# A new order inside an attention head: queries two heads ahead, transposes last, weight units paired anew

## The chip, the cores and the metric

The kernel runs on the 8 cores of one Trainium2 chip. Each core takes two of the 16 sequences and runs the same program; nothing passes between the cores. The metric is the device time of the slowest core, in microseconds, as the median of several executions.

## The reference, cut to what matters

A recurrent block comes first, then a block with two cross-attentions and an MLP. Only the two attentions are touched. Each has 16 heads of 128 and reads the same context, with the query `h` from a layer norm:

```python
qh = (q_in @ wq + bq).reshape(b, q_len, H, K)
kh = (kv_in @ wk + bk).reshape(b, t, H, K)
vh = (kv_in @ wv + bv).reshape(b, t, H, K)
# one more key and value row, bias_k and bias_v, is appended
logits = jnp.einsum('bqhk,bthk->bhqt', qh, kh) / scale
weights = jax.nn.softmax(logits, axis=-1)
ctx = jnp.einsum('bhqt,bthk->bqhk', weights, vh).reshape(b, q_len, H * K)
return ctx @ wo + bo
```

## The kernel before, in words

All large products run as three matmuls on a high and a low part (`hi*hi + hi*lo + lo*hi`), so every operand exists twice. ScalarE or VectorE rounds a value into its high part, and VectorE (GpSimd for weights) subtracts to get the low part.

The heads of an attention run one after another. Heads are numbered through both attentions, 0 to 31; `turn(0)`, `turn(1)` and `turn(2)` stand before, between and behind the attentions and hold the layer norms. For a head g the work is, by name of the helper:

- TensorE: `query` (12 matmuls), `score` (6), `turn_probs` (2 transposes of the probabilities), `context` (4), `output` (12, added into sums that stay open in PSUM for the whole attention). In most heads there is also a `key` (12) or a `value` (13) of a later head: keys in even heads, values in odd ones.
- ScalarE: `query_high`, `exponent` (exponentials of the scores), `prob_high`, `context_part`, `context_high`, `key_high` and `value_high`.
- VectorE: `query_low`, `maximum` (row maximum and its negation), `normalise` (denominators, reciprocal, multiply), `prob_low`, `add_context`, `context_low`, `key_low` and `value_low`.

Each engine runs its instructions in the written order, and `head(g)` of each engine's program sets that order by hand. Semaphores order the engines against each other. The query bank, the score bank, the bank of transposed probabilities and the context bank exist once; queries, probabilities and contexts in SBUF exist twice, by `g % 2`. TensorE's order before is:

```python
        def head(g):
            query(g)
            if g % H:
                turn_probs(g - 1)
            else:
                open_sums(g // H)
            if g % H >= 2:
                output(g - 2)
            score(g)
            if g % H:
                context(g - 1)
```

Weights come as 96 units of two 128x512 pieces each, in a ring of ten slots. One DMA loads a unit into `raw`. ScalarE copies its first piece into `w_hi` and VectorE its second (`split_high_act`, `split_high_dve`), and GpSimd subtracts for both pieces of `w_lo` (`split_low`), 192 subtracts in all. `split_steps` says in which step a unit is copied, two heads ahead of its first use as a rule. A unit for an attention head holds a `q` piece (for `query`) and an `o` piece (for `output`) of one head, and its slot is free when that head's `output` is done.

## Time and profile before

| | |
|---|---|
| median of 3 runs | 549.98 us (548.88 to 550.95) |
| the profiled execution's own time | 548.72 us |
| its span on the slowest core, core 0 | 546.9 us |
| spans of the other cores | 542.6 to 545.6 us |
| TensorE matmul busy | 486.1 us, 89% |
| TensorE weight loads busy | 426.2 us, 78% |
| VectorE busy | 387.2 us, 71% |
| ScalarE busy | 230.0 us, 42% |
| GpSimd busy | 312.8 us, 57% |
| chain that ended last | TensorE 58%, VectorE 28%, issue 8%, ScalarE 5% |

The span runs from the first to the last instruction of a core; the device time lies 1.8 us above it. A busy share is an average over stages. The chain follows the work that ended last back to the start, at each step to what released it. In the first attention the heads run from about 244 to 347 us, in the second from about 372 to 472 us.

### The profile page before, as it was taken

To read this page: it belongs to the slowest core of one execution; us is meant where nothing else is said; L and a number is where in the kernel's file an instruction comes from. 1 tells how busy PE (TensorE), PEld (TensorE's weight loads), DVE (VectorE), ACT (ScalarE), POOL (GpSimd) and SP (SyncE) were. 2 spreads that over 40 slices of the span, in tenths; PEclk is the share of its full clock that TensorE was granted. 3 is DMA by queue.
4 is the path that set the end of the run, shared out by engine and by line. 5 is a ranking of instruction groups with operands and counts; after the bars stand their busy time and mean duration, and the time that the engine had idled before them with its cause. 6 is when DMAs were issued, how large, how long until landed. Compare 5 with 4: busy or idle time off the path is not lost.

```text
span 546.9 us, 8882 instructions; the slowest of 8 cores (542.6 to 546.9 us)
## 1 busy us (share of the span) xinstructions
PE 486.1 (89%) x3210; PEld 426.2 (78%) x3210; DVE 387.2 (71%) x794; ACT 230.0 (42%) x617; POOL 312.8 (57%) x267
## 2 busy tenths in 40 slices
PE   8799949999998767987999998878999999678996
PEld 6469936666687767977999898767989999658996
DVE  4697989999676798556676767754767676536662
ACT  3634700000344335255456555435555455326451
POOL 0184948888558288305564757821566664307992
PEclk9859969999989788999999999997999999868999
DMA  8962420000132242332252433330424262412501
GB/s 213 333 233 77 155 77 2 1 1 1 40 110 83 82 149 78 111 121 78 78 188 85 153 114 119 117 138 16 124 108 152 80 183 88 153 40 66 167 0 40
DMA packets 16506, 56.80 MB, mean 104 GB/s; under 512 B 2256, under 2 KB 2512, under 8 KB 16336
## 3 DMA queue, kind: packets, MB, share of 16 engines
q1 hardware_dynamic: 16464, 56.24, 31.4%
q8 instruction: 26, 0.43, 0.3%
q14 instruction: 16, 0.13, 0.1%
HBM read 55.71 MB, written 0.52 MB: 103 GB/s over the span
## 4 chain that ended last, share of the span: by engine, by line
PE 58%; DVE 28%; issue 8%; ACT 5%; DMA 1%; DVEq 0%; SPq 0%; ACTq 0%
PE psum L1377 13%; PE psum L1318 8%; PE psum L341 7%; PE psum L323 7%; DVE w_hi L245 5%; PE psum L1331 4%; PE psum L877 4%; DVE a_neg_max L1208 2%; DVE psum L776 2%; PE psum L1348 2%; PE psum L906 2%; PE psum L1404 1%; PE psum L1409 1%; PE psum L338 1%; PE psum L1358 1%
## 5 line engine op out<-in xcount | busy, mean ns | idle before, releaser
L234 POOL TENSOR_TENSOR w_lo<-raw,w_hi 128x512 fp32r<-128x512 f32 x192 | 263.1, 1400 | 205.1 <-ACT w_hi L240 189.2
L245 DVE CAST w_hi<-raw 128x512 fp32r<-128x512 f32 x96 | 73.2, 793 | 3.4 <-DMA raw<-in_weights 3.4
L1318 PE MATMUL psum<-a_h_hi,w_hi 128*128 128x256 f32 x192 | 56.0, 292 | 7.2 <-DVE a_h_lo L248 7.1
L1377 PE MATMUL psum<-a_c_hi,w_hi 128*128 128x256 f32 x192 | 57.3, 299 | 2.8 <-DVE a_c_lo L252 2.6
L240 ACT ACTIVATE w_hi<-raw 128x512 fp32r<-128x512 f32 x96 | 55.6, 622 | 1.3 <-DMA raw<-in_weights 1.3
L1377 PE MATMUL psum<-a_c_hi,w_lo 128*128 128x256 f32 x192 | 55.1, 287 | 0.0
L1377 PE MATMUL psum<-a_c_lo,w_hi 128*128 128x256 f32 x192 | 54.9, 286 | 0.0
L1318 PE MATMUL psum<-a_h_hi,w_lo 128*128 128x256 f32 x192 | 54.7, 285 | 0.0
L1318 PE MATMUL psum<-a_h_lo,w_hi 128*128 128x256 f32 x192 | 54.7, 285 | 0.0
L1318 PEld LDWEIGHTS psum<-a_h_hi,w_hi 128*128 128x128 f32 x192 | 37.3, 194 | 8.8 <-issue 6.4
L1127 ACT ACTIVATE a_c_part<-psum,cols 128x256 f32<-128x256 f32 x32 | 15.2, 474 | 64.2 <-PE psum L1360 64.2
L1377 PEld LDWEIGHTS psum<-a_c_hi,w_hi 128*128 128x128 f32 x192 | 37.1, 193 | 6.2 <-issue 3.2
L323 PE MATMUL psum<-kv_hi,w_hi 128*128 128x256 f32 x128 | 40.2, 314 | 0.4 <-DVE k_lo L248 0.4
L341 PE MATMUL psum<-w_hi,kv_hi 128*128 128x256 f32 x128 | 40.1, 313 | 0.0
L323 PE MATMUL psum<-kv_lo,w_hi 128*128 128x256 f32 x128 | 37.7, 295 | 0.0
L323 PE MATMUL psum<-kv_hi,w_lo 128*128 128x256 f32 x128 | 37.7, 294 | 0.0
L1318 PEld LDWEIGHTS psum<-a_h_lo,w_hi 128*128 128x128 f32 x192 | 37.4, 195 | 0.0
L1377 PEld LDWEIGHTS psum<-a_c_lo,w_hi 128*128 128x128 f32 x192 | 37.2, 194 | 0.0
L1377 PEld LDWEIGHTS psum<-a_c_hi,w_lo 128*128 128x128 f32 x192 | 37.2, 194 | 0.0
L1318 PEld LDWEIGHTS psum<-a_h_hi,w_lo 128*128 128x128 f32 x192 | 37.1, 193 | 0.0
L341 PE MATMUL psum<-w_lo,kv_hi 128*128 128x256 f32 x128 | 36.7, 287 | 0.0
L341 PE MATMUL psum<-w_hi,kv_lo 128*128 128x256 f32 x128 | 36.7, 286 | 0.0
(195 smaller groups left out, 1371.8 us busy)
## 6 DMA issues: line engine op xcount, KB each, us to landing
raw<-in_weights SPq DMA_DIRECT2D x96, 512.0 KB, 4.1
r_sel_r<-in_sel_r SPq DMA_DIRECT2D x1, 1024.0 KB, 21.4
x<-in_x SPq DMA_DIRECT2D x1, 512.0 KB, 3.6
r_m<-in_sel_v SPq DMA_DIRECT2D x1, 512.0 KB, 7.1
r_k_t<-in_sel_v SPq DMA_DIRECT2D x1, 512.0 KB, 8.2
r_gate<-in_ctx SPq DMA_DIRECT2D x1, 512.0 KB, 11.7
r_state<-in_state SPq DMA_DIRECT2D x1, 512.0 KB, 20.6
out<-x SPq DMA_DIRECT2D x2, 256.0 KB, 2.1
```

The costliest lines, as they stand in the source:

```text
L234: nc.gpsimd.tensor_tensor(w_piece(n, 1, piece), raw_piece(n, piece), w_piece(n, 0, piece).bitcast(F32), ALU.subtract).then_inc(w_lo, 1)
L240: nc.scalar.activation(w_piece(n, 0, 0), raw_piece(n, 0), ACT.Copy).then_inc(w_hi[0], 1)
L245: nc.vector.tensor_copy(w_piece(n, 0, 1), raw_piece(n, 1)).then_inc(w_hi[1], 1)
L323: mm = nc.tensor.matmul(K_B, wp[a][:, off + c * P:off + c * P + P], kv[b][:, c, :], start=c == 0 and i == 0, stop=c == C - 1 and i == len( ...
L341: mm = nc.tensor.matmul(V_B, kv[b][:, c, s * L:s * L + L], wp[a][:, c * 2 * K:c * 2 * K + 2 * K], start=False, stop=c == C - 1 and i == le ...
L776: nc.vector.tensor_tensor(inflow[:, n % FLOW_RING, :, 1:L], seqs(k_t, c)[:, :, 0:L - 1], SPREAD_B[n % 2].rearrange("p (b t) -> p b t", b=G ...
L877: mm = nc.tensor.matmul(dst, wp[a][:, off:off + P], room[b][:, kc, :], start=kc == 0 and i == 0, stop=kc == C - 1 and i == len(PARTS) - 1)
L906: mm = nc.tensor.matmul(BA[c], mix2[DM * f:DM * f + DM, c * P:c * P + P], th[DM * f:DM * f + DM, :], start=True, stop=True)
L1127: nc.scalar.activation(s.by_sequence(c_part[g % 2][:, :]), CTX_B[:, :, 1, :], ACT.Identity, bias=v_gone[:, g:g + 1]).then_inc(c_biased, 1)
L1318: mm = nc.tensor.matmul(dst, wp[a][:, off + c * P:off + c * P + P], src[b][:, c, :], start=c == 0 and i == 0, stop=c == C - 1 and i == len ...
L1331: mm = nc.tensor.matmul(dst[:, b * L:b * L + L], left(one, b), right[two][:, b * L:b * L + L], start=i == 0, stop=i == len(PARTS) - 1)
L1377: mm = nc.tensor.matmul(out_bank(c), wp[a][:, PIECE + c * P:PIECE + c * P + P], src[b][:, :], start=False, stop=last and c % 2 == 1 and i ...
```

## The change

In `head(g)` of TensorE, scores come first, then the query of head g+2, key, context of head g-1, value, output of head g-2, and the transposes of head g itself at the end. The first head of an attention makes two queries ahead of its scores. ScalarE and VectorE follow with an order of their own. `turn(n)` loses the transposes and the high and low probabilities of the last head, which now stand in that head.

```diff
 # scalar
         def head(g):
-            query_high(g)
-            if g % H:
-                prob_high(g - 1)
-                context_part(g - 1)
+            if g % H == 0:
+                query_high(g)
+                query_high(g + 1)
             exponent(g)
-            if g % H:
-                context_high(g - 1)
+            if g % H + 2 < H:
+                query_high(g + 2)
             for u in keys_made("head", g):
                 s.key_high(act, u)
+            if g % H:
+                context_part(g - 1)
+                context_high(g - 1)
             for u in values_made("head", g):
                 s.value_high(act, u)
             s.split_high_act(act, "head", g)
+            prob_high(g)
 # vector
         def head(g):
-            query_low(g)
-            if g % H:
-                prob_low(g - 1)
+            if g % H == 0:
+                query_low(g)
+                query_low(g + 1)
             maximum(g)
             s.split_high_dve(dve, "head", g)
+            normalise(g)
+            if g % H + 2 < H:
+                query_low(g + 2)
+            for u in keys_made("head", g):
+                s.key_low(dve, u)
             if g % H:
                 add_context(g - 1)
-            normalise(g)
-            if g % H:
                 context_low(g - 1)
-            for u in keys_made("head", g):
-                s.key_low(dve, u)
             for u in values_made("head", g):
                 s.value_low(dve, u)
+            prob_low(g)
 # tensor
         def head(g):
-            query(g)
+            if g % H == 0:
+                query(g)
+                open_sums(g // H)
+                query(g + 1)
+            score(g)
+            if g % H + 2 < H:
+                query(g + 2)
+            for u in keys_made("head", g):
+                s.key(pe, u)
             if g % H:
-                turn_probs(g - 1)
-            else:
-                open_sums(g // H)
+                context(g - 1)
+            for u in values_made("head", g):
+                s.value(pe, u)
             if g % H >= 2:
                 output(g - 2)
-            score(g)
-            if g % H:
-                context(g - 1)
-            for u in keys_made("head", g):
-                s.key(pe, u)
-            for u in values_made("head", g):
-                s.value(pe, u)
+            turn_probs(g)
```

The weight units follow the new order of use. A unit holds the query piece of head g+2 and the output piece of head g-2; the first two units of an attention hold two queries each, the last two hold two outputs each.

```diff
+def head_unit(a, i):
+
+    g, end = a * H, a * H + H
+    if i < 2:
+        return [("q", g + 2 * i), ("q", g + 2 * i + 1)]
+    if i < H - 2:
+        return [("q", g + i + 2), ("o", g + i - 2)]
+    i -= H - 2
+    return [("o", end - 4 + 2 * i), ("o", end - 3 + 2 * i)]
...
             elif kind == "qo":
-                eng.wait_ge(o_mm, m + 1)
+                what, g = HEAD_PIECES[m][1]
+                eng.wait_ge(q_mm if what == "q" else o_mm, g + 1)
```

`split_steps` then places the copies of the units. Copies per head in the first attention, heads 0 to 15: before 2, 2, 1, 1, 2, 2, 1, 1, 2, 2, 1, 1, 2, 2, 2, 2 and two in `turn(1)`; changed 2, 2, 1, 1, 2, 2, 1, 1, 2, 2, 1, 1, 2, 1, 3, 3 and one in `turn(1)`. From head 16 on they are 1, 1, 2, 2, 1, 1, 2, 2 and so on in both; head 29 copies none in the changed kernel, and head 30 one. The unit with the queries of heads 2 and 3 is copied in the step `fv`, at the end of the recurrent block.

VectorE in head 5, from its maximum to the next head's, before (`a_c_sum` and `a_c_lo` belong to the context of head 4, `v_lo` to a value, `a_q_lo` to the query of head 6, and `a_p` to the probabilities of head 5):

```order
L1204 TENSOR_REDUCE a_row_max<-psum 128x2
L1208 TENSOR_SCALAR a_neg_max<-a_row_max 128x2
L245 CAST w_hi<-raw 128x512 x2
L1229 TENSOR_TENSOR a_c_sum<-psum,a_c_part 128x256
L1214 TENSOR_TENSOR a_denom<-a_row_sum,a_bias_exp 128x2
L1217 RECIPROCAL a_inv<-a_denom 128x2
L1219 TENSOR_TENSOR a_prob<-a_prob,a_inv 128x256
L252 TENSOR_TENSOR a_c_lo<-a_c_sum,a_c_hi 128x256
L252 TENSOR_TENSOR v_lo<-psum,v_hi 128x256
L248 SCALAR_TENSOR_TENSOR a_q_lo<-psum,cols,a_q_hi 128x256
L252 TENSOR_TENSOR a_p<-psum,a_p 128x2x128
```

The same stretch of VectorE in the changed kernel (`a_q_lo` is now of head 7):

```order
L1232 TENSOR_REDUCE a_row_max<-psum 128x2
L1236 TENSOR_SCALAR a_neg_max<-a_row_max 128x2
L271 CAST w_hi<-raw 128x512 x2
L1242 TENSOR_TENSOR a_denom<-a_row_sum,a_bias_exp 128x2
L1245 RECIPROCAL a_inv<-a_denom 128x2
L1247 TENSOR_TENSOR a_prob<-a_prob,a_inv 128x256
L274 SCALAR_TENSOR_TENSOR a_q_lo<-psum,cols,a_q_hi 128x256
L1257 TENSOR_TENSOR a_c_sum<-psum,a_c_part 128x256
L278 TENSOR_TENSOR a_c_lo<-a_c_sum,a_c_hi 128x256
L278 TENSOR_TENSOR v_lo<-psum,v_hi 128x256
L278 TENSOR_TENSOR a_p<-psum,a_p 128x2x128
```

The sum of the previous context has moved from ahead of the denominators to behind the query's low part.

ScalarE in head 5 before, from the high part of its query to the weight copies (`a_p` is of head 4, as are `a_c_part` and `a_c_hi`):

```order
L1107 ACTIVATE a_q_hi<-psum,cols 128x256
L1123 ACTIVATE a_p<-psum 128x2x128
L1127 ACTIVATE a_c_part<-psum,cols 128x256
L1115 ACTIVATE a_prob,a_row_sum<-psum,a_neg_max 128x128 x2
L1117 ACTIVATE a_bias_exp<-a_neg_max 128x2
L1134 ACTIVATE a_c_hi<-a_c_sum 128x256
L294 ACTIVATE v_hi<-psum 128x256
L240 ACTIVATE w_hi<-raw 128x512 x2
```

ScalarE in head 5 in the changed kernel, from its exponentials to the end of the head (`a_q_hi` is of head 7, `a_p` of head 5):

```order
L1141 ACTIVATE a_prob,a_row_sum<-psum,a_neg_max 128x128 x2
L1143 ACTIVATE a_bias_exp<-a_neg_max 128x2
L1133 ACTIVATE a_q_hi<-psum,cols 128x256
L1153 ACTIVATE a_c_part<-psum,cols 128x256
L1160 ACTIVATE a_c_hi<-a_c_sum 128x256
L320 ACTIVATE v_hi<-psum 128x256
L266 ACTIVATE w_hi<-raw 128x512 x2
L1149 ACTIVATE a_p<-psum 128x2x128
```

The high part of the probabilities still comes behind the weight copies, now of the same head's, and the context's part has moved behind the exponentials.

TensorE around the transposes of a head, before (the last matmuls of a query, the transposes, the first of an output):

```order
L1318 MATMUL psum<-a_h_lo,w_hi 128x256
L1318 MATMUL psum<-a_h_hi,w_lo 128x256
L1348 MATMUL psum<-const,a_prob 128x128 x2
L1377 MATMUL psum<-a_c_hi,w_hi 128x256
L1377 MATMUL psum<-a_c_lo,w_hi 128x256
```

In the changed kernel (the last matmuls of an output, the transposes, the first of the next head's scores):

```order
L1407 MATMUL psum<-a_c_lo,w_hi 128x256
L1407 MATMUL psum<-a_c_hi,w_lo 128x256
L1378 MATMUL psum<-const,a_prob 128x128 x2
L1361 MATMUL psum<-k_hi,a_q_hi 128x128
L1361 MATMUL psum<-k_lo,a_q_hi 128x128
```

The transposes have moved from between query and output to between output and scores.

## Rows read from the trace of the kernel before

**Rows 1.** Chain that ended last, 258 to 304 us: start us, us, what.

```profile
264.65 1.42 PE psum L1377 x12
270.73 1.42 PE psum L1377 x12
276.35 1.42 PE psum L1377 x12
...
301.43 1.42 PE psum L1377 x12
```

**Rows 2.** Waits, 257 to 345 us: engine line <- releaser: us, times, longest.

```profile
PE psum L1348 <- DVE a_prob L1219: 5.1, 7, 2.3
```

**Rows 3.** Timeline of VectorE, heads 7 and 8: start us, us, engine, line, operation.

```profile
292.27 0.17 DVE L1208 TENSOR_SCALAR a_neg_max<-a_row_max 128x2 f32<-128x2 f32 x1
...
293.57 0.16 DVE L1214 TENSOR_TENSOR a_denom<-a_row_sum,a_bias_exp 128x2 f32<-128x2 f32 x1 [0.37 <-ACT a_bias_exp L1117]
...
293.96 0.43 DVE L1219 TENSOR_TENSOR a_prob<-a_prob,a_inv 128x256 f32<-128x256 f32 x1
...
296.13 0.48 DVE L248 SCALAR_TENSOR_TENSOR a_q_lo<-psum,cols,a_q_hi 128x256 fp32r<-128x256 f32 x1 [1.07 <-ACT a_q_hi L1107]
296.53 0.41 DVE L252 TENSOR_TENSOR a_p<-psum,a_p 128x256 fp32r<-128x256 f32 x1
```

**Rows 4.** Timeline of VectorE and GpSimd, heads 5 and 6 and `turn(1)`.

```profile
278.88 0.75 DVE L1208 TENSOR_SCALAR a_neg_max<-a_row_max 128x2 f32<-128x2 f32 x1
279.57 1.54 POOL L234 TENSOR_TENSOR w_lo<-raw,w_hi 128x512 fp32r<-128x512 f32 x1
279.88 1.51 DVE L245 CAST w_hi<-raw 128x512 fp32r<-128x512 f32 x1
...
287.81 0.54 DVE L1214 TENSOR_TENSOR a_denom<-a_row_sum,a_bias_exp 128x2 f32<-128x2 f32 x1 [0.30 <-ACT a_bias_exp L1117]
...
352.12 1.35 DVE L252 TENSOR_TENSOR a_c_lo<-a_c_sum,a_c_hi 128x256 fp32r<-128x256 f32 x1 [0.48 <-ACT a_c_hi L1134]
```

**Rows 5.** Timeline of ScalarE and GpSimd, end of head 8.

```profile
299.54 0.42 ACT L1134 ACTIVATE a_c_hi<-a_c_sum 128x256 fp32r<-128x256 f32 x1
299.87 0.46 ACT L287 ACTIVATE k_hi<-psum,k_bias 128x256 fp32r<-128x256 f32 x1
300.22 1.14 ACT L240 ACTIVATE w_hi<-raw 128x512 fp32r<-128x512 f32 x2
300.92 5.27 POOL L234 TENSOR_TENSOR w_lo<-raw,w_hi 128x512 fp32r<-128x512 f32 x4 [3.20 <-ACT w_hi L240]
301.26 0.46 ACT L1107 ACTIVATE a_q_hi<-psum,cols 128x256 fp32r<-128x256 f32 x1
301.62 0.38 ACT L1123 ACTIVATE a_p<-psum 128x256 fp32r<-128x256 f32 x1
```

**Rows 6.** Timeline of VectorE: maxima of heads 0, 15, 17, 29 and 31.

```profile
245.77 0.42 DVE L1204 TENSOR_REDUCE a_row_max<-psum 128x2 f32<-128x256 f32 x1 [0.98 <-PE psum L1331]
...
342.82 0.42 DVE L1204 TENSOR_REDUCE a_row_max<-psum 128x2 f32<-128x256 f32 x1 [0.65 <-PE psum L1331]
...
380.91 0.42 DVE L1204 TENSOR_REDUCE a_row_max<-psum 128x2 f32<-128x256 f32 x1 [0.65 <-PE psum L1331]
...
456.14 0.42 DVE L1204 TENSOR_REDUCE a_row_max<-psum 128x2 f32<-128x256 f32 x1 [1.34 <-PE psum L1331]
...
469.76 0.42 DVE L1204 TENSOR_REDUCE a_row_max<-psum 128x2 f32<-128x256 f32 x1 [0.94 <-PE psum L1331]
```

**Rows 7.** Timeline of TensorE, last transposes and contexts of the attentions.

```profile
347.18 0.44 PE L1348 MATMUL psum<-const,a_prob 128*128 128x128 f32 x2 [2.00 <-DVE a_prob L1219]
...
349.98 0.39 PE L1358 MATMUL psum<-a_p,v_hi 128*128 128x256 f32 x1 [0.71 <-DVE a_p L252]
...
472.40 0.44 PE L1348 MATMUL psum<-const,a_prob 128*128 128x128 f32 x2 [2.21 <-DVE a_prob L1219]
```

**Rows 8.** Busy time by window: us, PE, PEld, DVE, ACT, POOL, granted clock, DMA share, GB/s.

```profile
256.80:260.40 3.60, 3.59 (x20) 3.39 (x20) 1.10 (x3) 1.35 (x4) 3.33 (x3) 0.65 0.00 0
```

More of the change, by code:

```diff
@@ L80, with pieces_used @@
 STEP_AT = {name: n for n, (name, *_) in enumerate(STEPS)}
+def head_unit(a, i):
[6 more added lines that the diff above has]
+    return [("o", end - 4 + 2 * i), ("o", end - 3 + 2 * i)]
+HEAD_PIECES = [head_unit(a, i) for a in range(ATT) for i in range(H)]
+PIECE_AT = {what: (n, side) for n, both in enumerate(HEAD_PIECES) for side, what in enumerate(both)}
+def pieces_used(kind, number):
+    if kind == "turn" and number:
+        return [("o", number * H - 2), ("o", number * H - 1)]
+    if kind != "head":
+        return []
+    i = number % H
+    used = [("q", number), ("q", number + 1)] if i == 0 else []
+    used += [("q", number + 2)] if i + 2 < H else []
+    return used + ([("o", number - 2)] if i >= 2 else [])
 def weight_units():
@@ L87, in weight_units @@
         used = []
-        if kind == "head":
-            used.append(("qo", number))
+        for what in pieces_used(kind, number):
+            used.append(("qo", PIECE_AT[what][0]))
         if kind == "mlp":
@@ L98, in weight_units @@
             last[unit] = n
-            if kind == "head" and unit[0] == "qo":
-                last[unit] = min(n + 2, STEP_AT[("turn", number // H + 1)])
-            elif kind == "mlp":
+            if kind == "mlp":
                 last[unit] = n + 1
@@ L124, in split_steps @@
             step = max(step, min(free + late, first - 1), free)
-        assert step <= first - (unit[0] in ("qo", "mlp")) and STEPS[step][0][0] != "recur"
+        assert step <= first - (unit[0] in ("qo", "mlp")) and STEPS[step][0][0] != "recur", (unit, step, first)
         at.setdefault(STEPS[step][0], []).append(n)
@@ L193, in weights_and_keys @@
     v_mm, v_hi, v_lo = sem("v_mm"), sem("v_hi"), sem("v_lo")
-    s_mm, ctx_mm, o_mm, f2_mm = sem("s_mm"), sem("ctx_mm"), sem("o_mm"), sem("f2_mm")
+    q_mm, s_mm, ctx_mm, o_mm, f2_mm = sem("q_mm"), sem("s_mm"), sem("ctx_mm"), sem("o_mm"), sem("f2_mm")
     proj_mm, wo_mm, fk_mm, fr_mm, fv_mm = sem("proj_mm"), sem("wo_mm"), sem("fk_mm"), sem("fr_mm"), sem("fv_mm")
@@ L355, in weights_and_keys @@
                   o_mm=o_mm, parts=parts, place_keys=place_keys, prepare_biases=prepare_biases, proj_mm=proj_mm,
-                  q_bias=q_bias, s_mm=s_mm, sel_ready=sel_ready, split_high_act=split_high_act,
+                  q_bias=q_bias, q_mm=q_mm, s_mm=s_mm, sel_ready=sel_ready, split_high_act=split_high_act,
                   split_high_dve=split_high_dve, split_low=split_low, v_bias_lo=v_bias_lo, v_gone=v_gone, v_lo=v_lo,
@@ L1079, in attention_programs @@
     h_hi, h_lo = sem("h_hi"), sem("h_lo")
-    q_mm, q_hi, q_lo = sem("q_mm"), sem("q_hi"), sem("q_lo")
+    q_mm, q_hi, q_lo = s.q_mm, sem("q_hi"), sem("q_lo")
     k_lo, v_lo = s.k_lo, s.v_lo
@@ L1144, in turn @@
             if n:
-                prob_high(n * H - 1)
                 kv_high(behind_probs)
@@ L1250, in turn @@
             if n:
-                prob_low(n * H - 1)
                 kv_low(behind_probs)
@@ L1322, in query @@
         def query(g):
-            s.wait_weights(pe, ("qo", g), 0)
+            n, side = PIECE_AT[("q", g)]
+            s.wait_weights(pe, ("qo", n), side)
             if g:
                 pe.wait_ge(q_lo, g)
-            product(Q_B, ("qo", g), 0, h, g // H if g % H == 0 else None).then_inc(q_mm, 1)
+            product(Q_B, ("qo", n), side * PIECE, h, g // H if g % H == 0 else None).then_inc(q_mm, 1)
         def by_sequence(dst, left, right):
@@ L1371, in open_sums, with add_product @@
                                  start=True, stop=False)
-        def add_product(unit, src, last):
-            wp = s.parts(unit)
+        def add_product(unit, side, src, last):
+            wp, off = s.parts(unit), side * PIECE
             for c in range(C):
                 for i, (a, b) in enumerate(PARTS):
-                    mm = nc.tensor.matmul(out_bank(c), wp[a][:, PIECE + c * P:PIECE + c * P + P], src[b][:, :],
+                    mm = nc.tensor.matmul(out_bank(c), wp[a][:, off + c * P:off + c * P + P], src[b][:, :],
                                           start=False, stop=last and c % 2 == 1 and i == len(PARTS) - 1)
@@ L1381, in output @@
         def output(g):
-            s.wait_weights(pe, ("qo", g), 1)
+            n, side = PIECE_AT[("o", g)]
+            s.wait_weights(pe, ("qo", n), side)
             pe.wait_ge(c_lo, g + 1)
-            add_product(("qo", g), c_s[g % 2], g % H == H - 1).then_inc(o_mm, 1)
+            add_product(("qo", n), side, c_s[g % 2], g % H == H - 1).then_inc(o_mm, 1)
         def make_keys(heads):
@@ L1393, in turn @@
             if n:
-                turn_probs(n * H - 1)
                 output(n * H - 2)
@@ L1443, in tensor @@
                 pe.wait_ge(g_lo, j)
-                add_product(("mlp", j - 1), c_s[(j - 1) % 2], j == FC).then_inc(f2_mm, 1)
+                add_product(("mlp", j - 1), 1, c_s[(j - 1) % 2], j == FC).then_inc(f2_mm, 1)
     return bundle("Programs", sync=sync, gpsimd=gpsimd, scalar=scalar, vector=vector, tensor=tensor)
@@ L1561, in unit @@
             return v_w[n]
-        parts = {"r": lambda: rec_w[n][2 * half:2 * half + 2], "qo": lambda: (q_w[n], o_w[n]),
+        parts = {"r": lambda: rec_w[n][2 * half:2 * half + 2],
+                 "qo": lambda: [(q_w if what == "q" else o_w)[g] for what, g in HEAD_PIECES[n]],
                  "k": lambda: (k_w[2 * n], k_w[2 * n + 1]), "mlp": lambda: (fc1[n], fc2[n])}
```

## The prediction, made before the changed kernel ran

> **What bounds the kernel now.** I read the chain of waits first, then TensorE's waits in the heads, then one head at a time in the timelines of VectorE, ScalarE and GpSimd. In the chain, the projection of the contexts (`output`, twelve matmuls) comes once a head, so its starts give the heads' pitch [rows 1]. Two heads without a wait take 6.08 (with a value product) and 5.62 (with a key product) us, so four heads of TensorE's work alone need 2 x (6.08 + 5.62) = 23.4 us. The four heads from 276.35 to 301.43 take 25.08. The 1.7 us between are waits of the transposes for the normalised probabilities; in the heads of the first attention the transposes wait 5.1 us in 7 places [rows 2]. So TensorE bounds the heads, with small gaps.
>
> The softmax of a head runs over VectorE and ScalarE, and GpSimd gets in its way. With GpSimd idle the negated maximum takes 0.17 us, and the denominators start 1.3 us after it (ScalarE's exponentials lie between) [rows 3]. With a `w_lo` subtract running, the same small operation took 0.75 us, the denominators 0.54 where they take 0.16, a second weight copy 1.51, and the subtraction of a context's low part 1.35 [rows 3, 4]. Each of them ended just after a subtract did. A subtract whose turn falls in a VectorE copy is held too: 1.54 us [rows 4], against 1.3 where four took 5.27 [rows 5].
>
> **The change, part by part.** The matmuls, the copies and the bytes stay the same in number. What changes is the order.
>
> *TensorE.* The transposes of head g get the query of g+2, a key or value, the context of g-1 and the output of g-2 as cover behind the scores. That is at least 12 + 12 + 4 + 12 matmuls, some 4.8 us at 0.118 (12 in 1.42, [rows 1]). Taken alone it would end the waits: 25.1 less 23.4 is 1.7 us for four heads. Some 24 heads take part, so about 10 us.
>
> *VectorE and ScalarE.* Here the order closes a ring. Before, the sum of the previous context stood ahead of the normalisation, and ScalarE's high part of it right behind the exponentials. Now the sum stands behind the normalisation, `query_low` and `key_low`. ScalarE is in program order: `context_high` waits for that sum, behind it come the value's high part, the weight copies, and last `prob_high`. VectorE's `prob_low` waits for `prob_high`, and the next head's maximum is queued behind `prob_low`. So one head's maximum to the next one's is a single serial chain, whatever TensorE does.
>
> I add it up from the start of the maximum. The maximum takes 0.42, so the negation is issued at 0.46. GpSimd starts 0.70 after the first weight copy does (300.92 against 300.22), a copy on ScalarE is 0.52 (two from 300.22 to 301.26), `prob_high` 0.38 [rows 5], and `prob_low` holds VectorE for 0.4 [rows 3]. So where the head before copied one unit, its first of two subtracts ends 0.66 after the maximum's start. Where it copied two, four subtracts run, and the negation, just missing the end of the first, waits for the second at 1.4. Then, in the order of the ring: denominators to multiply 0.39, multiply 0.35, `query_low` and `key_low` 0.4 each, sum and its hop 0.45, `context_high` 0.33 (0.6 with a value's high part behind it), copies 0.52 each, `prob_high` and `prob_low` 0.8 [rows 3, 5].
>
> - One unit before, one now, value: release at 0.66. The second subtract, held by the copy (1.54), ends at 2.2, and the denominators wait for it. Multiply 2.6, `query_low` 2.95, sum 3.35, `context_high` 3.8, copy 4.4, next maximum 5.6.
> - One before, two now, key: the second copy comes after that subtract, 2.5. Multiply 2.8, sum 3.95, copies 4.7, next maximum 6.5.
> - Two before, two now, value: release 1.4, third subtract 2.9, second copy 3.2, fourth subtract 4.4, and only then the denominators. Multiply 4.8, sum 5.55, copies 6.6, next maximum 8.3.
> - Two before, one now, key: release 1.4, denominators after the third subtract at 2.9, multiply after the fourth at 4.25, sum 5.3, copy 6.1, next maximum 7.4.
>
> Four heads: 5.6 + 6.5 + 8.3 + 7.4 = 27.8 us. This is over the 23.4 of TensorE, so the ring becomes the bound, and four heads cost 27.8 - 25.1 = 2.7 more than now. Had GpSimd been idle throughout, the four kinds would have their denominators at 1.6, from there the same steps, and sum to about 21.5: TensorE would stay the bound.
>
> One of these terms has no row: no multiply of the probabilities stands under a running subtract in this trace. Unhindered it takes 0.43 [rows 3]. The nearest blocked row is the context's low part, with the same shape and two inputs in SBUF, at 1.35 [rows 4]. I take the blocked value, because the multiply reads two SBUF tensors as that row does. If it is not blocked, the last kind takes 6.1, four heads 26.5, and the sum below is about 8 us less. The Trainium skill, SBUF — State Buffer, in its section on the two separate sides of SBUF, says that VectorE and GpSimd share a pair of ports under an exclusive lock, taken for a whole instruction also by a VectorE operation with two SBUF inputs. By that rule the multiply waits, which gives 27.8 for four heads rather than 26.5.
>
> *Weight units.* Each head copies as many units as before, except at the end of the first attention: heads 13, 14 and 15 now copy 1, 3 and 3. The second unit of queries moves into `fv`; there its copies stand next to others, ScalarE and VectorE are ahead of TensorE's keys, and I give it 0. If that cover is wrong, it is one copy, 0.6 us.
>
> **The sum.** Starts of the maxima in the trace [rows 6]; "now" means the changed kernel.
>
> - Attention one, first to last maximum: 342.82 - 245.77 = 97.05 before. Now the first comes 1.4 later (the second head's query is ahead of it). Head 0 takes 7.4: 0.5 until `query_low(1)` frees the bank, 37 matmuls (4.4) and their start-up 0.4, then the value's high part, two copies and the probabilities 2.1. Head 1 takes 8.0 (third kind without a value), head 2 7.4, heads 3 to 10 two rounds of 27.8, heads 11 to 14 5.6, 6.5, 7.3 and 7.0. With the 1.4 it is 106.1: +9.0.
> - The last head: 349.98 - 342.82 = 7.2 from its maximum to its context before [rows 6, 7]. Now three copies meet six subtracts: the multiply starts at 6.8, the sum at 7.1, three copies until 9.7, `prob_low` ends 10.5. +3.4.
> - Attention two: the second query stands in front of the first scores and the ring of the first head, with no subtract running, gives most of that back: +0.8. From 380.91 to 456.14 twelve heads took 75.2; three rounds are 83.3: +8.1. Heads 29 and 30 have no subtracts running or no query left: 11.2 against 13.6, -2.4. Before the last transposes TensorE waits 2.21 [rows 7]; the output of head 29 (1.4) now stands there: -1.4.
>
> Together 9.0 + 3.4 + 0.8 + 8.1 - 2.4 - 1.4 = +17.5. The profiled execution took 548.72, so 566.2; its time is 1.3 under the median of the runs, 549.98, so I predict 567.
>
> **Rivals.** Half a per cent, 2.7 us, is about what a measurement of this kernel can tell from no change.
>
> - *TensorE stays the bound, faster.* The new cover works and the ring slips under it. That needs the four heads' ring to fall under 23.4, which it does if the subtracts mostly miss the softmax. For it: the idle ring is 21.5. Against it: the subtracts follow the copies, and the maximum follows them by 1.3 to 1.9 us in every head, so they meet by construction. It would give 1.7 x 6 = 10 less, and some 2 at the ends: 537. Chance 0.12.
> - *The ring closes, but blocking is only what the rows show now* (negation 0.75, second copy 1.51, nothing else, [rows 4]). Four heads then take 25.8, +0.7 a round, about +4, and +3 at the last head: 556. Chance 0.15.
> - *No change.* The gains in cover and the ring cancel, 549. Chance 0.07.
> - *The ring is longer still.* In two of the four kinds the negation is issued only 0.2 ahead of a subtract's end; if it misses, each loses 1.25, 2.5 a round, +15: 582. Or the granted clock falls: after the wait of 2.3 early in attention one [rows 2] it is 0.65 for 3.6 us [rows 8], and the ring makes TensorE wait up to 1.9 in one head of four; 1.5 a round is +9. Chance 0.12.
>
> **How the numbers follow.** The ring as summed has 0.54, with a range of its own of 558 to 576 (the unblocked multiply below, half of the missed subtract above). Slower holds 0.54 + 0.15 + 0.12 = 0.81, no change 0.07, faster 0.12. The range of 8 in 10 leaves out the faster case and the upper half of the last one: 552 to 581.
>
> **What would show it.** Right: the transposes wait for `a_prob` more, not less; the maximum waits no longer for the scores but follows `prob_low` back to back; pitches of the maxima repeat as about 5.6, 6.5, 8.3, 7.4; a multiply of over 1 us stands beside a `w_lo`. The first query waits vanish from the second head's scores. Wrong: if the transposes wait nowhere in the middle heads, the ring was not closed, and the cover won. If the ring is there with pitches near 25.8 for four, the blocking was mis-sized. If `w_lo` appears among TensorE's releasers, the units were the trouble, which I do not expect.

## The result, and the profile after

| | kernel before | changed kernel |
|---|---|---|
| time, median of the runs | 549.68 us | 567.0 us |
| ratio to before | 1 | 1.031, 95% interval 1.028 to 1.034 |
| profiled execution: own time, span | 548.72, 546.9 us | 567.61, 565.8 us |
| share of the chain that ended last: TensorE, VectorE, ScalarE | 58, 28, 5% | 45, 34, 11% |
| four heads in the middle of an attention | 25.1 us | 27.0 to 28.0 us |

The changed kernel is 3.1% slower. Line numbers below are the changed kernel's: maximum L1232, negation L1236, weight copies L266 (ScalarE) and L271 (VectorE), denominators L1242, multiply L1247, subtract L260, transposes L1378.

First one whole head on VectorE, head 19, which copies two units behind a head that copied two (a row is its start, its time, the engine and line, the operation; in brackets the idle time ahead and what ended it):

```profile
406.70 0.41 DVE L1232 TENSOR_REDUCE a_row_max<-psum 128x2 f32<-128x256 f32 x1
407.15 1.01 DVE L1236 TENSOR_SCALAR a_neg_max<-a_row_max 128x2 f32<-128x2 f32 x1
408.07 0.41 DVE L271 CAST w_hi<-raw 128x512 fp32r<-128x512 f32 x1
408.41 1.51 DVE L271 CAST w_hi<-raw 128x512 fp32r<-128x512 f32 x1
409.84 1.24 DVE L1242 TENSOR_TENSOR a_denom<-a_row_sum,a_bias_exp 128x2 f32<-128x2 f32 x1
...
411.32 0.42 DVE L1247 TENSOR_TENSOR a_prob<-a_prob,a_inv 128x256 f32<-128x256 f32 x1
...
412.05 0.41 DVE L1257 TENSOR_TENSOR a_c_sum<-psum,a_c_part 128x256 f32<-128x256 f32 x1
...
414.54 0.42 DVE L278 TENSOR_TENSOR a_p<-psum,a_p 128x256 fp32r<-128x256 f32 x1 [0.83 <-ACT a_p L1149]
414.88 0.41 DVE L1232 TENSOR_REDUCE a_row_max<-psum 128x2 f32<-128x256 f32 x1
```

The same stretch on GpSimd:

```profile
405.63 1.27 POOL L260 TENSOR_TENSOR w_lo<-raw,w_hi 128x512 fp32r<-128x512 f32 x1 [3.19 <-ACT w_hi L266]
406.86 1.27 POOL L260 TENSOR_TENSOR w_lo<-raw,w_hi 128x512 fp32r<-128x512 f32 x1
408.10 1.54 POOL L260 TENSOR_TENSOR w_lo<-raw,w_hi 128x512 fp32r<-128x512 f32 x1
409.60 1.47 POOL L260 TENSOR_TENSOR w_lo<-raw,w_hi 128x512 fp32r<-128x512 f32 x1
```

And on ScalarE, from the exponentials to the probabilities' high part:

```profile
408.19 0.37 ACT L1141 ACTIVATE a_prob<-psum,a_neg_max 128x128 f32<-128x128 f32 x1 [1.86 <-DVE a_neg_max L1236]
...
412.50 0.42 ACT L1160 ACTIVATE a_c_hi<-a_c_sum 128x256 fp32r<-128x256 f32 x1 [2.67 <-DVE a_c_sum L1257]
412.83 0.37 ACT L320 ACTIVATE v_hi<-psum 128x256 fp32r<-128x256 f32 x1
413.09 0.62 ACT L266 ACTIVATE w_hi<-raw 128x512 fp32r<-128x512 f32 x1
413.61 0.62 ACT L266 ACTIVATE w_hi<-raw 128x512 fp32r<-128x512 f32 x1
414.13 0.38 ACT L1149 ACTIVATE a_p<-psum 128x256 fp32r<-128x256 f32 x1
```

Read the three together. The negation takes 1.01 and the denominators 1.24, where with GpSimd idle they take 0.17 and 0.16 [rows 3], and the second cast takes 1.51 where the first one takes 0.41. The negation and the denominators end as a subtract does (at 408.13 and 411.07), the cast 0.3 behind one (409.64). The maximum at 406.70, which reads PSUM, stands beside the first subtract and keeps its 0.41. ScalarE then waits 2.67 for the sum, copies two units, and only then makes the probabilities' high part; `prob_low` waits for it, and the next maximum follows without a wait. The ring is closed, 8.18 us long.

One head later, a multiply under a subtract, the case that had no row before (VectorE and GpSimd):

```profile
417.31 0.52 DVE L1242 TENSOR_TENSOR a_denom<-a_row_sum,a_bias_exp 128x2 f32<-128x2 f32 x1 [0.64 <-ACT a_bias_exp L1143]
417.78 1.26 POOL L260 TENSOR_TENSOR w_lo<-raw,w_hi 128x512 fp32r<-128x512 f32 x1
417.87 0.17 DVE L1245 RECIPROCAL a_inv<-a_denom 128x2 f32<-128x2 f32 x1
418.07 1.25 DVE L1247 TENSOR_TENSOR a_prob<-a_prob,a_inv 128x256 f32<-128x256 f32 x1
```

It takes 1.25 and not 0.43 [rows 3], and ends at 419.32, 0.28 behind the subtract. The Trainium skill, SBUF — State Buffer, in its section on the two separate sides of SBUF, has a VectorE operation with two inputs in SBUF and a GpSimd operation that reads SBUF take a shared pair of ports in turn, each for its whole instruction; the trace agrees. Not every operation on SBUF is held: the reciprocal, with one input, takes its 0.17 beside the same subtract.

Starts of the maxima that answer to [rows 6], heads 0, 15, 16, 17, 18, 21, 29 and 31 (19 and 20 stand above); from 17 on the pitches are 5.52, 6.48, 8.18 and 7.18, 27.36 together:

```profile
249.93 0.41 DVE L1232 TENSOR_REDUCE a_row_max<-psum 128x2 f32<-128x256 f32 x1
...
353.62 0.42 DVE L1232 TENSOR_REDUCE a_row_max<-psum 128x2 f32<-128x256 f32 x1
...
389.72 0.41 DVE L1232 TENSOR_REDUCE a_row_max<-psum 128x2 f32<-128x256 f32 x1
...
394.70 0.41 DVE L1232 TENSOR_REDUCE a_row_max<-psum 128x2 f32<-128x256 f32 x1
...
400.22 0.41 DVE L1232 TENSOR_REDUCE a_row_max<-psum 128x2 f32<-128x256 f32 x1
...
422.06 0.41 DVE L1232 TENSOR_REDUCE a_row_max<-psum 128x2 f32<-128x256 f32 x1
...
477.83 0.41 DVE L1232 TENSOR_REDUCE a_row_max<-psum 128x2 f32<-128x256 f32 x1
...
489.10 0.41 DVE L1232 TENSOR_REDUCE a_row_max<-psum 128x2 f32<-128x256 f32 x1
```

TensorE's waits in the first attention (257 to 345 us, as in [rows 2]): what was 5.1 us in 7 places is now

```profile
PE psum L1378 <- DVE a_prob L1247: 9.7, 6, 4.2
```

Of this 4.2 falls in head 1 (2.3 before); the other five places make 5.5, where six made 2.8. The longer cover stands behind the scores, and the transposes wait longer nevertheless: what they wait for has moved further. Heads 17 to 20 as busy time by window, from maximum to maximum (columns as in [rows 8]); TensorE is busy for 23.88 of 27.36 us:

```profile
394.70:422.06 27.36, 23.88 (x186) 22.48 (x185) 21.36 (x48) 13.67 (x46) 16.26 (x13) 0.98 0.33 116
```

The waits have a follow-up. The transposes in the fourth kind of head (6, 10, 20, 24 and 28) all wait 1.7. Behind three of these waits the granted clock falls from 1.00 (2.4 GHz) to 0.50 (1.2 GHz); the query there takes 2.3 to 2.7 us in place of 1.48, and the next transposes are late for ScalarE. Behind the other two it stays at 1.00. The query after such a wait (the granted clock is third from the end):

```profile
420.27:422.57 2.30, 2.30 (x14) 2.30 (x14) 1.42 (x5) 1.21 (x3) 1.08 (x1) 0.60 0.06 23
```

The wait ahead of it, on TensorE:

```profile
419.38 0.33 PE L1378 MATMUL psum<-const,a_prob 128*128 128x128 f32 x1 [1.74 <-DVE a_prob L1247]
```

And ScalarE's `prob_high` behind the next transposes:

```profile
427.39 0.39 ACT L1149 ACTIVATE a_p<-psum 128x256 fp32r<-128x256 f32 x1 [0.50 <-PE psum L1378]
```

In such rounds (heads 7, 21 and 25) the first kind has a pitch of 6.1 to 6.2 and not 5.5, and four heads take 27.9 to 28.0.

### The profile page after: what moved, and what is told of

Read it like the earlier page. It is cut to its first block, busy times and chain, and to the rows that moved or that the text cites. A ratio compares the mean times of both kernels' runs of the same rounds, so it can differ in the third digit from the quotient of the medians.

```text
span 565.8 us, 8882 instructions; the slowest of 8 cores (559.5 to 565.8 us)
## 1 busy us (share of the span) xinstructions
PE 490.1 (87%) x3210; PEld 431.2 (76%) x3210; DVE 411.8 (73%) x794; ACT 229.9 (41%) x617; POOL 315.4 (56%) x267
## 4 chain that ended last, share of the span: by engine, by line
PE 45%; DVE 34%; ACT 11%; issue 9%; DMA 1%; DVEq 0%; ACTq 0%; SPq 0%
PE psum L1347 8%; PE psum L1407 7%; PE psum L367 6%; PE psum L349 5%; DVE w_hi L271 5%; ACT w_hi L266 4%; PE psum L903 4%; DVE a_neg_max L1236 3%; DVE a_prob L1247 3%; DVE a_denom L1242 2%; DVE psum L802 2%; DVE a_p L278 2%; PE psum L932 2%; PE psum L1434 1%; PE psum L1439 1%
## 5 line engine op out<-in xcount | busy, mean ns | idle before, releaser
L260 POOL TENSOR_TENSOR w_lo<-raw,w_hi 128x512 fp32r<-128x512 f32 x192 | 265.7, 1414 | 221.5 <-ACT w_hi L266 205.6
L271 DVE CAST w_hi<-raw 128x512 fp32r<-128x512 f32 x96 | 75.6, 819 | 2.2 <-DMA raw<-in_weights 2.2
L1347 PE MATMUL psum<-a_h_hi,w_hi 128*128 128x256 f32 x192 | 59.8, 312 | 9.1 <-DVE a_h_lo L274 6.9
L1407 PE MATMUL psum<-a_c_hi,w_hi 128*128 128x256 f32 x192 | 55.3, 288 | 4.7 <-DVE a_c_lo L278 4.6
L1347 PE MATMUL psum<-a_h_hi,w_lo 128*128 128x256 f32 x192 | 57.0, 297 | 0.0
L1347 PE MATMUL psum<-a_h_lo,w_hi 128*128 128x256 f32 x192 | 56.9, 296 | 0.0
L266 ACT ACTIVATE w_hi<-raw 128x512 fp32r<-128x512 f32 x96 | 55.7, 620 | 1.9 <-DMA raw<-in_weights 1.9
L1347 PEld LDWEIGHTS psum<-a_h_hi,w_hi 128*128 128x128 f32 x192 | 39.1, 204 | 12.0 <-issue 9.9
L1141 ACT ACTIVATE a_prob<-psum,a_neg_max 128x128 f32<-128x128 f32 x64 | 22.9, 363 | 46.1 <-DVE a_neg_max L1236 46.1
L1347 PEld LDWEIGHTS psum<-a_h_lo,w_hi 128*128 128x128 f32 x192 | 39.6, 206 | 0.0
L1347 PEld LDWEIGHTS psum<-a_h_hi,w_lo 128*128 128x128 f32 x192 | 39.3, 205 | 0.0
```

Of the source, the lines that this page charges most:

```text
L260: nc.gpsimd.tensor_tensor(w_piece(n, 1, piece), raw_piece(n, piece), w_piece(n, 0, piece).bitcast(F32), ALU.subtract).then_inc(w_lo, 1)
L266: nc.scalar.activation(w_piece(n, 0, 0), raw_piece(n, 0), ACT.Copy).then_inc(w_hi[0], 1)
L271: nc.vector.tensor_copy(w_piece(n, 0, 1), raw_piece(n, 1)).then_inc(w_hi[1], 1)
L1141: nc.scalar.activation(prob[b2][:, b, :], S_B[:, b * L:b * L + L], ACT.Exp, scale=SCALE, bias=neg_max[b2][:, b:b + 1], accum_out=row_sum[b ...
L1347: mm = nc.tensor.matmul(dst, wp[a][:, off + c * P:off + c * P + P], src[b][:, c, :], start=c == 0 and i == 0, stop=c == C - 1 and i == len ...
L1407: mm = nc.tensor.matmul(out_bank(c), wp[a][:, off + c * P:off + c * P + P], src[b][:, :], start=False, stop=last and c % 2 == 1 and i == l ...
```

## The experiments

Theory: the new order makes one head's maximum to the next a serial ring over VectorE and ScalarE, and GpSimd's subtracts, which follow the copies by construction, fall on its negation, casts, denominators and multiply. Rivals: the serial order is too long even without the subtracts; the copies ahead of `prob_high` are the cost; the new pairing of the units is; the transposes' place on TensorE is. Ratios are to runs of the kernel before on the same chip, whose median was 551.8 to 552.6 there.

| run | time, us | ratio (95%) | four heads, us |
|---|---|---|---|
| changed, short subtracts | 536.61 | 0.972 (0.970 to 0.975) | 23.46 |
| before, short subtracts | 534.46 | 0.969 (0.967 to 0.972) | 23.39 |
| changed, copies ahead of the sum | 550.79 | 0.998 (0.995 to 1.000) | 24.9 |
| changed, copies behind the exponentials | 546.01 | 0.987 (0.984 to 0.990) | 25.0 |
| changed, `prob_high` ahead of the copies | 567.7 | 1.028 (1.025 to 1.032) | 26.8 |
| changed, old units | 582.69 | 1.057 (1.049 to 1.064) | 23.8 to 31.0 |
| before, new units | 556.78 | 1.010 (1.004 to 1.016) | 25.1 (heads 1 to 4: 28.8) |
| changed, transposes ahead of the output | 574.99 | 1.042 (1.036 to 1.049) | 27.3 to 30.2 |
| changed, paced subtracts | 537.64 | 0.975 (0.969 to 0.980) | 23.5 |
| paced, late low part | 544.98 | 0.989 (0.985 to 0.992) | 23.5 |
| paced, late low part but at the end | 536.65 | 0.971 (0.967 to 0.976) | 23.5 |
| before, paced subtracts | 552.19 | 1.001 (0.998 to 1.004) | 25.1 |

**Short subtracts in both orders.**

```diff
-                nc.gpsimd.tensor_tensor(w_piece(n, 1, piece), raw_piece(n, piece), ...
+                cut = 8 if kind == "head" else PIECE
+                nc.gpsimd.tensor_tensor(w_piece(n, 1, piece)[:, 0:cut], raw_piece(n, piece)[:, 0:cut], ...
```

For these units the products with the low part read the high one in its place, so both kernels leave the low parts of the weights out. The changed kernel:

> The changed kernel with GpSimd's subtract cut to 8 of 512 columns for the units that are copied in the heads; the products with the low weights read the high ones there, so the output's low parts are left out, while the matmuls, copies and bytes stay. Theory (the ring is the bound because GpSimd's subtracts hold up the negation, the second cast, the denominators and the multiply): nothing is held up, the ring falls under TensorE's 23.4 us for four heads, the pitches of the maxima go from 27.0 to 27.9 for four heads to 23.4 to 24, and the time from 567 to 536 (532 to 541). Rival 1 (the serial order alone, with the sum behind the normalisation and the copies ahead of prob_high, is longer than TensorE's work): pitches stay over 25.1 for four heads, time 549 or more. Rival 2 (the pairing of the units costs it): no change to speak of, 560 or more.

The kernel before:

> The same cut of the subtracts in the kernel before (low parts of the weights left out in the same way). Theory: the transposes' waits for the probabilities shrink, since less holds up VectorE; four heads go from 25.1 towards 23.4, six rounds of it 10 us, so 538 to 543, and the changed kernel with the same cut is as fast or faster by up to 1%. Rival 1: the kernel before with the cut is faster than the changed one with the cut by 2% or more.

Measured: 536.61 and 534.46. The old order came out 4 us under the 538 to 543 expected of it, and the changed kernel is no faster than it. Four heads of the changed order, as busy time by window:

```profile
285.25:308.71 23.46, 23.46 (x196) 23.05 (x195) 15.06 (x48) 14.22 (x46) 2.17 (x12) 1.00 0.42 136
```

Four heads of the old order:

```profile
283.09:306.47 23.38, 23.38 (x196) 22.97 (x196) 14.94 (x46) 13.90 (x46) 2.18 (x12) 1.00 0.45 136
```

TensorE is busy throughout, in both. So the ring without the subtracts is short enough, the rival of the serial order falls, and so does that of the pairing (the units are the same here). And with the subtracts short the new cover buys nothing in the middle heads: the old order was held up by the same subtracts.

**Where the copies stand.**

```diff
             if g % H:
                 context_part(g - 1)
+            s.split_high_act(act, "head", g)
+            if g % H:
                 context_high(g - 1)
             for u in values_made("head", g):
                 s.value_high(act, u)
-            s.split_high_act(act, "head", g)
             prob_high(g)
```

> The changed kernel with one line moved: ScalarE's weight copies stand ahead of context_high, in the 2 us in which it waits for the sum, and no longer between the value's high part and prob_high. Theory: the copies (0.52 each) leave the ring, and the subtracts start some 2 us earlier after the maximum, so that those of a single unit end ahead of the next negation; heads behind a single unit run at TensorE's 5.85, heads behind two units still lose 1.1 to 1.5, four heads take 26 instead of 27.4, time 558 (550 to 562). Rival (blocking counts for nothing, the ring is only its own sum): four heads lose 6 copies, 3.1 us, and fall to 24.3, time 548. Rival 2 (units): no change, 567.

Measured: 550.79, ratio 0.998; pitches of four heads 8.62, 5.07, 5.33 and 5.93. The likeliest value missed by 7 us. Not both heads behind two units lose, but only the one that copies two behind two. The four together, 24.95, are 2.4 less than in the changed kernel and 1.5 above TensorE's work.

The same line right behind `exponent(g)`:

> The changed kernel with ScalarE's weight copies right behind the exponentials and no pacing of GpSimd: the paced kernel without its wait. Theory (GpSimd has to be kept out of the stretch from the negation to the multiply): the subtracts of a single unit end ahead of the next negation, but those of two units in two heads running still meet the denominators and the multiply; one head of four takes over 8, four heads 24.5 to 25.5 as with the copies ahead of the sum (24.9), time 549 (543 to 554). Rival (the place of the copies alone makes the paced kernel's gain): four heads 23.5, time 538.

Measured: 546.01; pitches 8.60, 5.34, 5.66 and 5.36, 24.96 for four heads, as the theory had it. The long head on VectorE (each row ends with a subtract or 0.3 behind one):

```profile
394.86 1.52 DVE L271 CAST w_hi<-raw 128x512 fp32r<-128x512 f32 x1
...
396.30 1.25 DVE L1242 TENSOR_TENSOR a_denom<-a_row_sum,a_bias_exp 128x2 f32<-128x2 f32 x1
...
397.79 1.25 DVE L1247 TENSOR_TENSOR a_prob<-a_prob,a_inv 128x256 f32<-128x256 f32 x1
...
400.25 1.46 DVE L278 TENSOR_TENSOR a_c_lo<-a_c_sum,a_c_hi 128x256 fp32r<-128x256 f32 x1 [0.48 <-ACT a_c_hi L1160]
```

And the copies behind `prob_high`, the two last lines of ScalarE's head exchanged:

```diff
-            s.split_high_act(act, "head", g)
             prob_high(g)
+            s.split_high_act(act, "head", g)
```

> The changed kernel with prob_high ahead of the weight copies on ScalarE. The copies leave the ring here too, but the subtracts now start at the next maximum, on top of its negation and denominators. Theory (place of the subtracts decides): what the copies give, 0.5 to 1.0 a head, the later subtracts take back; four heads stay at 27 to 28.5, time 563 to 573. Rival (the copies ahead of prob_high are the cost, blocking is not): four heads fall by 3.1 to 24.3, time 548.

Measured: 567.7, four heads 26.8. The copies have left the ring here, and little is won in four heads and nothing in the time, since the first subtract now starts with the maximum (GpSimd, then VectorE, in one head):

```profile
407.14 1.28 POOL L260 TENSOR_TENSOR w_lo<-raw,w_hi 128x512 fp32r<-128x512 f32 x1 [3.45 <-ACT w_hi L266]
...
411.61 1.25 DVE L1247 TENSOR_TENSOR a_prob<-a_prob,a_inv 128x256 f32<-128x256 f32 x1
```

So it is the place of the subtracts that counts, not the copies' own 0.52.

**The units.** The old pairing under the new order:

```diff
 def head_unit(a, i):
-    ...
+    return [("q", a * H + i), ("o", a * H + i)]
```

> The changed kernel's order in a head with the old pairing of the weight units (query and output of the same head), so only the pairing is undone. A unit then lives five heads, and the units are copied in other heads: 2, 2, 1, 1, 1, 1, 2, 2, 0, 2, 2, 2, 0, 2, 1, 1 in the first attention, four in the turn between, and in the second a pattern of 2, 0, 2. Theory (the ring of the order, lengthened by the subtracts that follow the copies): pitches go with the copies of a head and the head before, about 8.1 for 2 behind 2, 7.2 for 1 behind 2, 6.2 for 0 behind 2, 6 for 2 behind 0; three heads of 2, 0, 2 take some 20.3, 6.75 a head against 6.9 now; the last head of the first attention (one copy, not three) gives back 2 to 3; time 562 (556 to 567). Rival (the pairing costs the time): back to 550 or under.

Measured: 582.69, over by 20. The theory priced the copies and left out the weights' arrival: TensorE's weight loads now wait for the subtracts themselves (waits, 245 to 500 us; PEld is the weight load, L1341 the query, L358 a value):

```profile
PEld psum L1341 <- POOL w_lo L254: 11.2, 10, 2.5
...
PEld psum L358 <- POOL w_lo L254: 10.3, 6, 2.2
...
DVE w_hi L265 <- DMA raw<-in_weights: 8.7, 8, 2.0
```

A unit that is held for five heads frees its place in the ring of ten late, and its successor comes late: the copies wait for it (the last line, L265 is VectorE's copy; in the changed kernel no copy waits there), and many stand one head ahead of their use in place of two. Under the new order the new pairing is worth some 15 us (582.69 against 567.0; by the ratios 2.6%). Alone, in the old order:

> The kernel before with the new pairing of the weight units alone (query of head g+2 with output of head g-2), its order in a head unchanged. A unit then still lives three heads, and the copies of a head stay as they are but for heads 0, 13, 14 and the turn. Theory: the pairing is there to make room for the new order and has no effect of its own: 550 (547 to 554), the same. Rival 1 (it costs): 556 or more. Rival 2 (it gains 15 us in either order, as between the two pairings under the new order): 535 to 545.

Measured: 556.78, 1.0% slower, so the expectation missed. The middle heads keep their 25.1. Most of the loss is where the pairing puts three copies into one head, 0 and 14. Head 1 takes 10.99 in place of 8.20, and from head 15's maximum to head 16's it is 35.53 in place of 31.99; heads 13 and 14 give 1.9 back. The transposes of the heads behind the three copies wait 3.50 and 3.06 (2.33 and 2.00 before, the latter in [rows 7]; TensorE):

```profile
258.01 0.69 PE L1372 MATMUL psum<-const,a_prob 128*128 128x128 f32 x2 [3.50 <-DVE a_prob L1242]
...
349.75 0.69 PE L1372 MATMUL psum<-const,a_prob 128*128 128x128 f32 x2 [3.06 <-DVE a_prob L1242]
```

**The transposes' place.**

```diff
-            if g % H >= 2:
-                output(g - 2)
             turn_probs(g)
+            if g % H >= 2:
+                output(g - 2)
```

> The changed kernel with the transposes of head g ahead of the output of head g-2 on TensorE (transposes last is undone, the rest stays). Theory (ring on VectorE and ScalarE): in the heads behind two units the multiply ends later than the product ahead of the transposes, so their start hardly moves, and prob_high waits for the copies, not for them; pitches stay as 5.5, 6.5, 8.2, 7.2 within 0.2, time 567 (562 to 570). Rival (the place of the transposes on TensorE costs the time): 550 to 556. What could go the other way: the output behind the transposes delays the next scores in the heads where TensorE is late, up to 1.4 in one head of four.

Measured: 574.99, slower than the changed kernel and above the 562 to 570 expected. The rival falls, and the proviso at the end came true. The transposes wait 33.7 us in 17 places (245 to 500 us; 19.7 in 15 in the changed kernel):

```profile
PE psum L1378 <- DVE a_prob L1247: 33.7, 17, 4.2
```

The output comes after that wait, and the next maximum waits for its scores, which in the changed kernel it nowhere does (VectorE):

```profile
424.50 0.43 DVE L1232 TENSOR_REDUCE a_row_max<-psum 128x2 f32<-128x256 f32 x1 [0.65 <-PE psum L1361]
```

Transposes last is thus a gain within the new order; the loss of the change is not there.

**Keeping GpSimd out of the softmax.** On top of the copies behind the exponentials:

```diff
     def gpsimd(pool):
+        pending = []
         for kind, number in (name for name, *_ in STEPS[STEP_AT[("turn", 0)]:]):
-            s.split_low(pool, kind, number)
+            pending += [(n, piece) for n in SPLIT_AT.get((kind, number), ()) for piece in range(2)]
+            if kind == "head":
+                pool.wait_ge(probs, number + 1)
+            count = 3 if kind == "head" and number % H < H - 2 else len(pending)
+            s.subtract(pool, pending[:count])
+            pending = pending[count:]
```

> The changed kernel with the weight copies of ScalarE right behind the exponentials, and GpSimd paced: in each head it waits for the multiply of that head's probabilities, and then makes at most three subtracts; what is left over goes to the next head. All the work is there. Theory: negation, casts, denominators and multiply meet no subtract any more, only the context's low part does (up to 0.9); the ring falls under TensorE's work, four heads take 23.4 to 24.5, time 543 (537 to 549), faster than the kernel before. Rival (serial order alone is too long): four heads over 25.1, time over 552.

Measured: 537.64, 2.5% faster than the kernel before with all of the work. Four heads as busy time by window:

```profile
279.33:302.81 23.48, 23.48 (x197) 23.07 (x195) 17.95 (x48) 13.78 (x46) 15.86 (x13) 1.00 0.40 136
```

And one head on VectorE and GpSimd, the multiply (L1255 here) and the subtract that it lets go:

```profile
287.50 0.43 DVE L1255 TENSOR_TENSOR a_prob<-a_prob,a_inv 128x256 f32<-128x256 f32 x1
...
288.00 1.29 POOL L262 TENSOR_TENSOR w_lo<-raw,w_hi 128x512 fp32r<-128x512 f32 x1 [1.92 <-DVE a_prob L1255]
...
289.67 1.15 DVE L280 TENSOR_TENSOR a_c_lo<-a_c_sum,a_c_hi 128x256 fp32r<-128x256 f32 x1 [0.48 <-ACT a_c_hi L1168]
```

GpSimd makes as many subtracts as ever, and TensorE has no wait in these heads. The context's low part is still held (1.15 here, 1.53 in the next head), and in every other head the negation for a little (0.47). Against the run without the wait (546.01, four heads 25.0) the pacing is worth 1.5 us in four heads. The low part was then moved to the next head, behind the casts:

```diff
             s.split_high_dve(dve, "head", g)
+            if g % H >= 2:
+                context_low(g - 2)
             normalise(g)
...
             if g % H:
                 add_context(g - 1)
-                context_low(g - 1)
```

The low part of the last head but one then stands in the turn.

> As the paced kernel, and the low part of a context is taken one head later, behind the casts, where no subtract runs. Theory: the last blocked instruction of the ring goes; four heads at TensorE's 23.4 to 23.7, time 539 (535 to 545), within 3 of the changed kernel with short subtracts (536.6). Rival (the low part was not on the ring): the same as the paced kernel within 0.3%.

Measured: 544.98, slower than the paced kernel. The middle heads were at TensorE's work already, and at the end of an attention the output waits for the late low part: from head 15's maximum to head 16's it is 40.6 in place of 35.0. TensorE's waits, 245 to 500 us (L1417 is the output):

```profile
PE psum L1417 <- DVE a_c_lo L280: 12.6, 6, 3.5
```

With the old place kept in the last two heads (`if 2 <= g % H < H - 1` above, and `if g % H >= H - 2` for the old line):

> As the paced kernel, with the low part of a context one head later, but in the last two heads of an attention where it was, so that the output at the turn doesn't wait for it. Theory: the middle heads are at TensorE's work already and stay at 23.5 for four; the first heads of each attention win 2.4 (from 88.2 and 86.1 to 86.3 and 85.5 between the first and last maximum, as in the run with the late low part), and the turn falls back from 40.6 to 35: time 535 (532 to 539). Rival (the late low part costs elsewhere too): 541 to 545.

Measured: 536.65, not to be told from the paced kernel (0.967 to 0.976 against 0.969 to 0.980). Last, the pacing and the copies behind the exponentials in the old order, by the same diff:

> The kernel before, its order in a head and its units unchanged, with the two steps of the paced kernel alone: ScalarE's weight copies right behind the exponentials, and GpSimd waiting for the multiply of the head, three subtracts a head at most. Theory (the subtracts on top of the softmax are what keeps both orders from TensorE's work): four heads fall from 25.1 to 23.4 to 24.2, time 540 (535 to 545), with the old order. Rival (the gain of the paced kernel needs the new cover of the transposes): four heads stay near 25, time 547 or more.

Measured: 552.19, no gain; the theory missed here. The old order has the context's low part right behind the multiply, where the paced subtracts now stand, and the output of that same context right behind the transposes. TensorE waits for the low part and for the weights (257 to 469 us; L1385 is the output, PEld its weight load):

```profile
PEld psum L1385 <- POOL w_lo L236: 12.5, 14, 1.5
...
PE psum L1385 <- DVE a_c_lo L254: 9.6, 14, 1.3
```

So the new order is not wrong in itself. Its output stands at the end of a head and starts 2.5 to 2.9 us behind the low part that it needs (paced kernel, middle heads); in the old order with the same pacing it starts 0.15 to 0.5 behind. So the new order has room for subtracts behind the multiply, which the old one lacks. What it can't bear is subtracts on top of its softmax.

## Why the prediction was right, and where it missed

The ring was closed as described: `prob_low` to maximum back to back, the transposes waiting more, a multiply of over 1 us beside a subtract. That the subtracts make it longer than TensorE's work is shown by the short subtracts (23.46 for four heads). Its pitches were given as 5.6, 6.5, 8.3, 7.4 and measured as 5.52, 6.48, 8.18, 7.18.

By the terms of the sum, in the profiled executions:

- First to last maximum of attention one: 103.7 against 97.05, +6.6; given was +7.6 beside the late start. Most heads were up to 0.2 shorter than given, head 7 half a us longer (the clock, below).
- First maximum: 4.2 later, where 1.4 was given. From the first query to it are 7.1 us now and were 5.3, so the second query ahead of the scores cost 1.8, and this term was too small. On five of the eight cores the granted clock is 0.50 there now, and the stretch takes 8.3. The other 2.4 is a later start of the first query (242.86 against 240.47) between the two cores profiled as slowest. The change doesn't seem to be its cause: over the eight cores this start lies at 236.2 to 240.5 before and 236.6 to 242.9 now, with medians of 238.5 and 238.8. Without it the sum is +16.5, and +17.5 was predicted; with it +18.9.
- Last head of attention one and start of the second: 41.1 from head 15's maximum to head 17's against 38.1, +3.0; +4.2 was given. The last head itself was +3.0 for 3.4. The +0.8 for the start was wrong: the second query's cost and the empty ring cancel.
- Heads 17 to 28: 83.13 against 75.23, +7.9 (8.1 given). Heads 29 and 30: -2.35 (-2.4).
- End: -0.4, where -1.4 was given for the output that fills TensorE's wait ahead of the last transposes. This step failed. The transposes' start is set by the multiply and not by what stands ahead of them, and it came 2.98 after the maximum, against 2.64 before; between transposes and context another output stands as it did.

That 567 was met so closely is in part luck: the terms missed by +2.8, -1.0, -1.2, -0.2 and +1.0, and the largest of these is mostly the start of a core. The four kinds of head are not luck: where the clock held, each pitch came within 0.22 of its value, and the rows above show the steps.

The missed negation was priced in a rival as 1.25 in two of four kinds. It came only in heads 8, 22 and 26, behind the heads that the lower clock had lengthened (0.85 to 0.93 in place of 0.30), and cost nothing: the second cast then met no subtract (0.41), and these heads took 6.34 to 6.41. The lower clock was a rival as well; it does come, but it costs some 0.5 in four heads in half of the rounds, and only where TensorE is late for `prob_high`.

The units were given 0 for the copies that moved into `fv`, and the medians of the first query's start above, 0.3 apart, do not speak against that. But the pairing was priced by its copies alone. The runs show two things behind it: three copies in one head cost even in the old order (behind heads 0 and 14), and without the new pairing the new order would have been at 1.057. The weights' arrival, which did not appear in the sum, is what the pairing buys.

The prediction held that with GpSimd idle TensorE would stay the bound, and the runs bear that out; and it took it as given that the subtracts meet the softmax. They need not: one wait on GpSimd and a line moved on ScalarE keep them apart.

## What to carry to other kernels

Before an order is changed to give one engine more cover, add up the loop that the new order closes over the other engines, with what blocks them; the cover counts only while that loop is shorter than the engine's work. Work on an engine that is idle half of the time is not free if it holds up another engine's short operations on the critical loop: give it a start (here, behind the multiply) and a quota a head. Move a copy out of a chain only after asking what its landing will trigger, and where.

## What the runs showed of the hardware

- Beside a 128x512 subtract on GpSimd (1.27 us), VectorE's negation, casts, denominators, multiply and context's low part, all on operands in SBUF, took up to 1.54, down to a negation of 128x2 that needs 0.17: they ended as the running subtract did, or up to 0.3 behind it. A maximum, a sum or a low part that reads PSUM kept its 0.41 to 0.48. So did the reciprocal its 0.17, though its one operand lies in SBUF (8 of 8 beside a subtract). How small an operation is does not decide.
- The casts hold GpSimd as well: its subtract takes 1.54 when a cast falls into its start, and 1.27 undisturbed.
- After like waits of 1.7 of the transposes the granted clock fell to 0.50 in three rounds of five, and the next query took 2.3 to 2.7 (mean clock 0.60 from 420.27 to 422.57, where the fall came late). In the other two it stayed at 1.00 and the query was not lengthened. In the paced kernel, where TensorE has no wait in the middle heads, it stays at 1.00.
